# Gamma and beta sums of W2 split between VectorE and TensorE, with new first and last lists, in a four-layer graph network

### Which function is being tuned?

```python
h = relu(layernorm(x)); x = x + L0(h, adj)      # degree-normalised aggregation
h = relu(layernorm(x)); x = x + L1(h, adj)      # attention, two hops
h = relu(layernorm(x)); x = x + L2(h, adj)      # hypergraph convolutions
h = relu(layernorm(x)); x = x + L3(h, adj)      # softmax over nodes
# inside L2, H = 512 hidden features in HC = 4 chunks of 128:
h = relu(hypergraph_conv(x, adj, W1, b1))
h = layer_norm(h, gamma, beta)
y = hypergraph_conv(h, adj, W2, b2)
```

### Which lines change?

Per chunk of W2, VectorE multiplies by gamma (and by beta) and adds the chunks up, in `sum_w2`; TensorE then sums each of the two results over the partitions with one product of ones. `busy_clock` makes three identity products in place of four. ScalarE's `h3_mask` waits for one more semaphore, which the piece `h3m_lo_part` of the graph before sets. The opening lists of all engines are longer and in another order (VectorE's reaches the first step at graph 9, before 6; TensorE's and ScalarE's at 7, before 4; GpSimd's at 8, before 5), and the closing lists are in another order. The steps themselves are the same.

```diff
-WARM = 4
+WARM = 3
...
             def h3_mask(g):
                 first_use(act, g, mask_in, 16)
                 act.wait_ge(h3_done, g.n + 1)
+                wait(act, h3m_split, g.n)
...
             @once
+            def sum_w2():
+                dve.wait_ge(w2_in, 16 * 3)
+                for dst, factor in ((w2_mean, gamma_sb), (beta_w2, beta_sb)):
+                    dve.tensor_scalar(dst[:], w2_raw[:, 0, :], factor[:, 0:1], None, ALU.mult)\
+                        .then_inc(w2_centre, 1)
+                for c in range(1, HC):
+                    for n, (dst, factor) in enumerate(((w2_mean, gamma_sb), (beta_w2, beta_sb))):
+                        dve.wait_ge(w2_centre, 2 * c - 1 + n)
+                        dve.scalar_tensor_tensor(dst[:], w2_raw[:, c, :], factor[:, c:c + 1], dst[:],
+                                                 ALU.mult, ALU.add).then_inc(w2_centre, 1)
+
+            @once
             def scale_w2():
                 dve.wait_ge(w2_in, 16 * 3)
                 dve.wait_ge(scaled_products, 1)
                 dve.tensor_scalar(w2_mean[:], B3[:, 0:F], 1.0 / H, None, ALU.mult).then_inc(w2_centre, 1)
-                dve.wait_ge(w2_centre, 1)
+                dve.wait_ge(w2_centre, 2 * HC + 1)
...
             def beta_product():
                 pe.wait_ge(k2u_filled, 1)
-                pe.wait_ge(w2_in, 16 * 3)
-                group(B3[:, 0:F], [(gamma_sb[:, c:c + 1].to_broadcast([P, P]), w2_raw[:, c, :])
-                                   for c in range(HC)])
-                group(B3[:, F:2 * F], [(beta_sb[:, c:c + 1].to_broadcast([P, P]), w2_raw[:, c, :])
-                                       for c in range(HC)]).then_inc(scaled_products, 1)
+                pe.wait_ge(consts_done, 1)
+                pe.wait_ge(w2_centre, 2 * HC)
+                ones = ones_zeros[:, 0:1].to_broadcast([P, P])
+                group(B3[:, 0:F], [(ones, w2_mean[:])])
+                group(B3[:, F:2 * F], [(ones, beta_w2[:])]).then_inc(scaled_products, 1)
```

The start of VectorE's and TensorE's opening lists, where the pieces that the change names stand:

```diff
 VectorE
-                (mean0, 2), (edge_inv, 1), (stats1, 0), (mean1, 0), (edge_hi_part, 1), (h0_lo, 1), (degree, 3),
-                (edge_inv, 2), (degree_clamp, 3), (edge_hi_part, 2), (sum_bias, 0), (lo_k2u, 0), (h1_lo, 0),
-                (lo_k10, 0), (gb_lo_part, 1), (g2s_lo_part, 0), (si_add, 0), (stats0, 3), (node_inv, 0),
...
+                (mean0, 2), (s_sum, 0), (incidence, 2), (gb_lo_part, 0), (lo_k10, 0), (h0_lo, 1),
+                (fill_scores, 0), (stats1, 0), (edge_inv, 1), (edge_clamp, 2), (edge_hi_part, 1), (mean1, 0),
+                (degree, 3), (edge_inv, 2), (node_clamp, 0), (lo_k2u, 0), (h1_lo, 0), (stats0, 3),
+                (edge_hi_part, 2), (sum_w2, 0), (si_add, 0), (mean0, 3), (sum_bias, 0), (g2s_lo_part, 0),
...
 TensorE
-            opening = ((busy_clock, 0), (l0_transposes, 0), (l0_gates, 0), (l0_incidence, 0),
-                (score_products, 0), (l0_aggregate, 0), (l0_transposes, 1), (beta_product, 0),
-                (h1_transposes, 0), (l0_gates, 1), (l1_product2, 0), (l1_spread, 0), (l0_incidence, 1),
...
+            opening = ((busy_clock, 0), (l0_transposes, 0), (l0_incidence, 0), (l0_gates, 0),
+                (score_products, 0), (l0_transposes, 1), (l0_aggregate, 0), (h1_transposes, 0),
+                (l1_product2, 0), (l0_gates, 1), (l1_spread, 0), (l0_incidence, 1), (l0_aggregate, 1),
+                (l1_products10, 0), (l1_transpose, 0), (beta_product, 0), (l0_transposes, 2), (l1_hop1, 0),
```

More of the change, by code:

```diff
@@ L340, in _ @@
                 (load_w2, 0), (load_rows, 0), (load, 3), (load_bias, 0), (load_v, 0), (load_w1, 0),
-                (load_qk, 0), (load, 4), (load_mask, 0), (load, 5), (load, 6))
+                (load_qk, 0), (load, 4), (load_mask, 0), (load, 5), (load, 6), (load, 7), (load, 8))
             closing = ((store, -9), (store, -8), (store, -7), (store, -6), (store, -5), (store, -4),
@@ L349, in step @@
                         piece(g)
-            run_steps(step, G, opening, 7, 2, closing)
+            run_steps(step, G, opening, 9, 2, closing)
             for i in range(2):
@@ new lines, in _ @@
+            opening = ((edge_lo_part, 0), (rstd0, 0), (adj_lo_part, 0), (degree_scale, 0), (shift0, 0),
+                (rstd0, 1), (degree_scale, 1), (rstd0, 2), (shift0, 1), (x1_sum, 0), (adj_lo_part, 1),
+                (rstd1, 0), (shift1, 0), (degree_scale, 2), (edge_lo_part, 1), (shift0, 2), (x1_sum, 1),
+                (rstd0, 3), (edge_lo_part, 2), (adj_lo_part, 2), (x1_bias, 0), (degree_scale, 3), (x1_bias, 1),
+                (rstd1, 1), (shift0, 3), (shift1, 1), (x2_sum, 0), (x1_sum, 2), (rstd2, 0), (shift2, 0),
+                (adj_lo_part, 3), (rstd1, 2), (shift1, 2), (x2_sum, 1), (edge_lo_part, 3), (base_x, 0),
+                (rstd0, 4), (degree_scale, 4), (base_h2, 0), (base_x, 1), (shift0, 4), (x1_sum, 3),
+                (x1_bias, 2), (rstd2, 1), (shift2, 1), (rstd1, 3), (edge_lo_part, 4), (shift1, 3),
+                (base_beta, 0), (rstd0, 5), (x2_sum, 2), (degree_scale, 5), (rstd4, 0), (shift0, 5),
+                (adj_lo_part, 4), (hidden_scale, 0), (base_sum, 0), (base_x, 2), (edge_lo_part, 5),
+                (base_beta, 1), (x1_sum, 4), (rstd2, 2), (x1_bias, 3), (shift2, 2), (rstd1, 4), (shift1, 4),
+                (x1_bias, 4), (base_h2, 1), (adj_lo_part, 5), (x2_sum, 3), (rstd0, 6), (rstd3, 0), (shift3, 0),
+                (rstd4, 1), (hidden_scale, 1), (degree_scale, 6), (base_beta, 2), (shift0, 6), (base_h2, 2),
+                (base_x, 3), (rstd2, 3), (x1_sum, 5), (base_sum, 1), (shift2, 3), (base_sum, 2), (rstd0, 7),
+                (rstd1, 5), (h3m_lo_part, 0), (shift1, 5), (rstd4, 2), (edge_lo_part, 6), (x2_sum, 4),
+                (rstd3, 1))
@@ new lines, in _ @@
+            closing = ((hidden_scale, -6), (degree_scale, -1), (shift3, -7), (shift0, -1), (adj_lo_part, -2),
+                (rstd2, -4), (base_h2, -5), (base_beta, -5), (base_sum, -5), (x1_sum, -2), (shift2, -4),
+                (base_x, -4), (rstd1, -2), (shift1, -2), (x1_bias, -3), (h3m_lo_part, -7), (base_h2, -4),
+                (rstd4, -5), (edge_lo_part, -1), (base_beta, -4), (hidden_scale, -5), (x2_sum, -3),
+                (x1_bias, -2), (rstd3, -6), (rstd2, -3), (shift3, -6), (shift2, -3), (adj_lo_part, -1),
+                (base_x, -3), (x1_sum, -1), (rstd4, -4), (hidden_scale, -4), (base_beta, -3), (rstd1, -1),
+                (shift1, -1), (base_sum, -4), (h3m_lo_part, -6), (x2_sum, -2), (base_h2, -3), (rstd2, -2),
+                (rstd3, -5), (shift2, -2), (shift3, -5), (x1_bias, -1), (base_sum, -3), (base_beta, -2),
+                (rstd4, -3), (hidden_scale, -3), (rstd3, -4), (shift3, -4), (base_x, -2), (base_h2, -2),
+                (h3m_lo_part, -5), (base_sum, -2), (x2_sum, -1), (h3m_lo_part, -4), (rstd2, -1), (shift2, -1),
+                (rstd4, -2), (base_x, -1), (base_h2, -1), (hidden_scale, -2), (rstd3, -3), (shift3, -3),
+                (rstd4, -1), (hidden_scale, -1), (h3m_lo_part, -3), (rstd3, -2), (base_beta, -1), (shift3, -2),
+                (base_sum, -1), (h3m_lo_part, -2), (rstd3, -1), (shift3, -1), (h3m_lo_part, -1))
@@ L484, in step @@
                         piece(g)
-            run_steps(step, G, opening, 5, 0, closing)
+            run_steps(step, G, opening, 8, 0, closing)
         @block.scalar
@@ new lines, in _ @@
+            opening = ((adj_hi_copy, 0), (edge_columns, 0), (hi_gates, 0), (norm0, 0), (l0_copies, 0),
+                (edge_scale, 0), (s_hi_copy, 0), (gb_copy, 0), (hi_k10, 0), (norm0, 1), (agg_scale, 0),
+                (l0_copies, 1), (adj_hi_copy, 1), (adj_hi_copy, 2), (hi_k2u, 0), (norm1, 0), (h1_hi, 0),
+                (edge_scale, 1), (g2s_copy, 0), (hi_w1, 0), (norm0, 2), (gb_copy, 1), (scores, 0),
+                (agg_scale, 1), (s_hi_copy, 1), (transition, 0), (trans_copy, 0), (edge_scale, 2),
+                (q1_copy, 0), (l0_copies, 2), (norm0, 3), (norm1, 1), (adj_hi_copy, 3), (h1_hi, 1),
+                (s_hi_copy, 2), (gb_copy, 2), (g2s_copy, 1), (hi_w2, 0), (scores, 1), (agg_scale, 2),
+                (transition, 1), (trans_copy, 1), (norm2, 0), (l0_copies, 3), (q1_copy, 1), (norm1, 2),
+                (hi_mv, 0), (sh_hi_copy, 0), (h1_hi, 2), (g2s_copy, 2), (gb_copy, 3), (edge_scale, 3),
+                (scores, 2), (s_hi_copy, 3), (agg_scale, 3), (transition, 2), (hidden_relu, 0),
+                (trans_copy, 2), (norm0, 4), (q1_copy, 2), (norm2, 1), (l0_copies, 4), (norm1, 3),
+                (adj_hi_copy, 4), (sh_hi_copy, 1), (h1_hi, 3), (edge_scale, 4), (gb_copy, 4), (g2s_copy, 3),
+                (scores, 3), (agg_scale, 4), (adj_hi_copy, 5), (sz_hi_copy, 0), (transition, 3), (norm0, 5),
+                (s_hi_copy, 4), (trans_copy, 3), (hidden_relu, 1), (norm2, 2), (edge_scale, 5), (q1_copy, 3),
+                (l0_copies, 5), (norm1, 4), (sh_hi_copy, 2), (h1_hi, 4), (gb_copy, 5), (g2s_copy, 4),
```

(125 more changed lines are left out.)

122 lines of the change are left out of this document (19 added, 103 removed).

### What does the profiler show before the change?

One profiled execution on the slowest core, in us unless ns is written; L12 is line 12 of the kernel. 1 busy time (PEld: TensorE's weight loads), 2 busy tenths in 40 slices (PEclk: granted clock), 3 DMA queues, 4 the chain that ended last, 5 costly groups with the idle time before them and its releaser, 6 DMA issues.

```text
span 1535.1 us, 37432 instructions
## 1 busy us (share of the span) xinstructions
PE 1509.8 (98%) x9776; PEld 1340.5 (87%) x9776; DVE 1391.9 (91%) x6035; ACT 1257.9 (82%) x3723; POOL 1302.6 (85%) x2707
## 2 busy tenths in 40 slices
PE   7899999999999999999999999999999999999996
PEld 5788888888888888888888888888888888888885
DVE  5899999999999999999999999999999999999985
ACT  5788888888888888888888888888888888888874
POOL 3888888888888888888888888888888888888884
PEclk9999999999999999999999999999999999999999
DMA  5101111111111111111111111111111111111000
GB/s 151 29 29 40 35 32 37 37 32 33 42 32 32 42 32 33 41 34 32 37 37 32 35 40 32 32 43 32 32 43 32 32 37 37 32 36 39 31 12 21
DMA packets 78752, 57.02 MB, mean 37 GB/s; under 512 B 9168, under 2 KB 78160, under 8 KB 78544
## 3 DMA queue, kind: packets, MB, share of 16 engines
q1 hardware_dynamic: 78544, 54.63, 11.8%
HBM read 37.82 MB, written 16.78 MB: 36 GB/s over the span
## 4 chain that ended last, share of the span: by engine, by line
PE 96%; DVE 1%; SPq 1%; issue 1%; ACT 0%; DMA 0%; POOL 0%; DVEq 0%; ACTq 0%; POOLq 0%
PE bank L1051 88%; PE bank L1197 2%; PE bank L1131 2%; PE bank L1104 2%; PE bank L1215 1%; PE bank L1147 1%; PE bank L1152 1%; SPq L277 0%; DMA bk<-bk 0%; DVE w_lo L696 0%; DVE stats L776 0%; SPq L327 0%; SPq L330 0%; SPq L333 0%; DVE w L750 0%
## 5 line engine op out<-in xcount | busy, mean ns | idle before, releaser
L374 POOL TENSOR_TENSOR rstd<-mean_var,minus_half 128x1 f32<-128x1 f32 x640 | 348.6, 551 | 19.6 <-DVE mean_var L781 19.5
L539 ACT ACTIVATE h<-x,shift,rstd 128x256 f32<-128x256 f32 x384 | 229.6, 599 | 39.7 <-POOL shift L388 33.1
L1051 PE MATMUL bank<-w_hi,h1t_hi 128*128 128x258 f32 (+1 forms) x512 | 184.4, 360 | 1.2 <-DVE h1t_lo L878 1.2
L430 POOL TENSOR_TENSOR x<-hop_max,x1b 128x256 f32<-128x256 f32 x128 | 93.9, 734 | 97.8 <-DVE hop_max L918 97.8
L1051 PE MATMUL bank<-w_lo,h1t_hi 128*128 128x258 f32 (+1 forms) x512 | 174.7, 341 | 0.0
L1051 PE MATMUL bank<-w_hi,h1t_lo 128*128 128x258 f32 (+1 forms) x512 | 173.0, 338 | 0.0
L776 DVE BATCH_NORM_STATS2 stats<-x 128x6 f32<-128x256 f32 x384 | 160.9, 419 | 3.1 <-POOL x L405 2.3
L405 POOL TENSOR_TENSOR x<-agg_relu,x_in 128x256 f32<-128x256 f32 x128 | 94.3, 736 | 80.5 <-ACT agg_relu L574 80.4
L1051 PE MATMUL bank<-w_hi,sz_hi 128*128 128x256 f32 x512 | 153.2, 299 | 1.4 <-DVE sz_lo L934 1.4
L1051 PE MATMUL bank<-w_hi,sz_lo 128*128 128x256 f32 x512 | 143.4, 280 | 0.0
L1051 PE MATMUL bank<-w_lo,sz_hi 128*128 128x256 f32 x512 | 143.0, 279 | 0.0
(11 more groups left out here) (171 smaller groups left out, 6186.7 us busy)
## 6 DMA issues: line engine op xcount, KB each, us to landing
x_in<-x SPq DMA_DIRECT2D x128, 128.0 KB, 2.1
out<-y SPq DMA_DIRECT2D x128, 128.0 KB, 1.9
adj_t<-adj_tr SPq DMA_DIRECT2D x128, 64.0 KB, 1.9
adj_in<-adj SPq DMA_DIRECT2D x128, 64.0 KB, 1.8
w<-wk SPq DMA_DIRECT2D x3, 256.0 KB, 4.0
w<-w0t SPq DMA_DIRECT2D x2, 256.0 KB, 3.0
w_raw<-w2t SPq DMA_DIRECT2D x1, 512.0 KB, 4.1
w<-w1t SPq DMA_DIRECT2D x1, 512.0 KB, 7.2
```

The lines of the kernel that those rows point to most:

```text
L374: pool.tensor_tensor(r, mean_var[n][:, g.s, 1:2], minus_half[:], ALU.pow)\
L430: pool.tensor_tensor(x2[:, g.s, :], hop_max[:, g.s2, :], x1b[:, g.s2, :], ALU.add)\
L539: act.activation(dst, src, ACT.Relu, bias=shift[n][:, g.s:g.s + 1], scale=rstd[n][:, g.s:g.s + 1]).then_inc(done, 1)
L1051: mm = pe.matmul(dst, a, b, start=start and i == 0, stop=stop and i == len(pairs) - 1, skip_group_check=not (start and stop))
```

### How long did it take before?

| | us |
|---|---|
| median of 3 runs | 1540.11 |
| lowest to highest | 1539.43 to 1541.16 |
| profiled execution | 1536.87 |
| its span (first to last instruction) | 1535.1 |
| TensorE (PE) busy | 1509.8 (98% of the span) |
| VectorE (DVE) busy | 1391.9 (91%) |
| ScalarE (ACT) busy | 1257.9 (82%) |
| GpSimd (POOL) busy | 1302.6 (85%) |

### What happened to the run time?

Change in run time: +0.25%.

The changed kernel takes 1541.78 us (median of 20 runs, 1538.59 to 1544.28) against 1538.25 us of the kernel before in the same 20 comparisons; the ratio is 1.0025, 95% interval [1.0019, 1.0031]. It is slower, by 3.5 us between the medians and about 3.8 us by the ratio. The span of its profiled execution is 1540.0 us, 4.9 us above that of before; the execution itself took 1541.82 us.

What follows compares the result with a forecast made beforehand. TensorE sets the pace past the fill, so the fill decides: 4.2 - 2.4 - 1.3 leaves the first hop 0.5 us late, and 0.5 - 2.8 = -2.3 us. Predicted 1537.8 us, range 1533.5 to 1543.0.

Steps and rivals of the forecast that it cites:

- 4.3 us of freed TensorE work, 2.8 us regained by the longer lists: Fill, TensorE: removing two sums, less two new products, frees 4.3 us; later graphs regain an estimated 2.8 us in idle time.
- The transposes of h1 no longer wait for the sums: 1.3 us: Fill, TensorE: h1 complete at 18.47, its transposes waited until the sums ended near 19.8; removing them gains 1.3 us.
- The bias sum no longer blocks: 2.4 us; the chunk operations cost 4.2: Fill, VectorE: moving the 2.38 us load wait gains 2.4 us; eight chunk operations ahead of g2s_lo cost at most 4.2.
- One identity product less is soaked up: Fill, TensorE: one identity product less saves 1.6 us of engine time, but later loads and score products absorb most.
- Little from the drain: Last three graphs: their lists keep the same serial order, so little change was expected; no size given.
- The way to be slower: Fill: extra VectorE work delays first hops, idle TensorE stays at the lower clock (0.83), about 1544 us; slower given 0.17.

### Why was the prediction wrong?

Some names: h1 is the first graph's normalised input of the attention layer, h1t_lo the low part of its transpose, g2s_lo the low part of what the first of the two attention hops multiplies; both low parts are made by VectorE. "Late" is said of the result of the 65th graph, by one profiled execution, which is good to about 1 us.

**The main cause.** The sums of gamma and beta ran on TensorE for 4.8 us in a gap in which it had nothing else to do, and they were not on the path. The chain of the kernel before goes through the load of the bias, for which VectorE waited, and not through them:

```profile
14.27 5.95 DMA bk<-bk
20.24 0.44 DVE bk_sum L707
...
21.37 0.69 DVE w_lo L696
...
22.54 0.97 PE bank L1051 x6
```

Taking them out therefore freed no time on the path. It left the gap empty, with TensorE at the lower clock behind it, and put 2.98 us of operations on VectorE. With only the sums done the new way and all lists as before, the kernel took 1.0013 [1.0004, 1.0022] of the time before, and 1.0017 [1.0008, 1.0026] with VectorE's operations placed in its wait for the bias, so that the bias sum still started right behind its load (20.79 and 20.75 us). By these ratios between a half and two thirds of the measured 1.0025 [1.0019, 1.0031] comes with the sums, even when VectorE has room for them; the intervals are wide and overlap.

In the profile of the run with VectorE's operations in the wait, TensorE waited 3.54 us for h1, was granted 0.50 of its clock from 20 to 30 us (before 0.83), and the 65th result was 2.7 us late. Of that, 0.5 us is the load of the bias, which landed at 20.75 instead of 20.22; 0.7 the six products behind h1t_lo, at 0.42 us each instead of 0.28. W2 was scaled 1.6 us late (33.75), and the remaining 1.1 follow while the clock is down a second time, from 43.79 to 47.20 us, as it is not in the profile of before.

**The clock's share.** In the seven profiles in which TensorE's gap ahead of h1 was empty, it spent 13.7 to 23.9 of the first 51 us at 1.2 GHz; in the four in which the long sums or filler products stood there, 6.8 to 10.2. What that costs can be estimated from the executions themselves. The mean clock of the executions of the run with VectorE's operations in the wait was 0.9916, that of the kernel before beside it 0.9942. Among 32 executions of the unchanged kernel in one comparison, those at a mean clock of 0.992 took 1539.6 us on average and those at 0.996 took 1536.2, about 0.8 us per 0.001. By this slope the difference of 0.0026 is about 2 of the 2.4 us between the two means. That is a correlation, and a loose one (the three executions at 0.995 took 1539.0 us); the run that would raise the clock in the gap with the lists of before and VectorE free was not made. The Trainium skill, "TensorE: Matmul & The Clock Gate", section "HAM oscillation", tells of a kernel whose bursts of matmuls are parted by waits for loads: each wait throttles TensorE and the next burst starts at the low clock. The trace agrees, with products of 512 columns at 0.63 us behind the wait of 3.54 us, before 0.39.

**The new lists delay h1 too, and not by the clock; what that costs in the changed kernel is not shown.** With the sums as before, four identity products and the changed lists the kernel took 1.0020 [1.0011, 1.0028] at the mean clock of before (0.9945 against 0.9942). The order alone made h1 1.3 us late there (19.19 instead of 17.87): the second graph's transposes, now ahead of the first aggregate, waited 1.06 us for their input. But the long sums then stood behind a later piece of VectorE and held h1's transposes about 4 us more, which the changed kernel doesn't have. The two shares do not add: both delay the first hop of the first graph. With three filler products in TensorE's gap of the changed kernel the clock was back (0.88 from 10 to 20 us and 0.83 from 20 to 30), and TensorE instead waited 2.6 us for VectorE's g2s_lo; the ratio was 1.0018 [1.0009, 1.0027], not clearly better.

Point by point:

- *"4.3 us of freed TensorE work, 2.8 us regained by the longer lists."* This is the step that failed. The two products of ones took 1.0 us and not 0.5 (1.89 / 4 is the price of one), so some 3.8 us went; and freed work in a gap is only idle time: TensorE was busy 6.66 instead of 9.56 us from 10 to 20 us, waited 3.86 us for h1 there, and its whole busy time rose from 1509.8 to 1511.0 us. Nothing was regained: the first graph was already 2.65 us late behind its hops, not 0.5 (W2 scaled at 34.81 instead of 32.16), and the 65th result was 3.1 us late where -2.3 had been forecast.
- *"The transposes of h1 no longer wait for the sums: 1.3 us."* Wrong in sign, and not a gain on the path even where it came true. They came at 21.11 instead of 19.77 us, because the first aggregate moved from 14.00 to 16.27: the second transposes had been put ahead of it (1.4 us, as measured with the score products at the upper clock), and in this profile the score products took 3.6 instead of 1.9 us. With the lists of before and VectorE's operations in the wait the transposes did come 1.6 us sooner (18.21), and h1t_lo still came 0.5 us later, since it stands in VectorE's list behind the bias sum, whose load landed 0.5 us later.
- *"The bias sum no longer blocks: 2.4 us; the chunk operations cost 4.2."* The operations took 2.98 us, below the upper estimate. Of the 2.4 us at most 1.4 could be won by moving the wait alone, since the high part that h1t_lo needs was complete at 20.58 us and h1t_lo began at 21.98. Even these were not won: h1t_lo came at 22.25, and the bias sum now stood between it and g2s_lo.
- *"One identity product less is soaked up."* Right: with it put back the ratio was 1.0022 [1.0013, 1.0030].
- *"Little from the drain."* The profile loses 1.8 us there, but with the closing lists of before it was 1.0027 [1.0017, 1.0036], and the longer and the shorter drain occur with either lists. Right as far as shown.
- *The way to be slower* named what happened, first hops late behind VectorE and a lower clock; it was given 17% and 1544 us against the measured 1541.78. (Its 0.83 is a mean over a stretch with both levels; in the changed kernel that stretch had 0.67.) The base had been taken from three runs at 1540.11 us; over 20 it is 1538.25. That the measured time still lies inside the range of 1533.5 to 1543.0 is luck of that base.

**Open.** What of the measured 1.0025 is left beside the sums: which piece of the new opening lists costs most is not known, and restoring the order of four of them together gave 1.0024 [1.0014, 1.0033], no gain. And how much VectorE's operations cost in the changed lists: without six of the eight the ratio was 1.0010 [1.0000, 1.0019], better than the changed kernel's 1.0025 [1.0019, 1.0031], but the intervals touch.

### What carries over to other kernels?

Before counting work taken off the busiest engine as a gain, look at whether the chain goes through it and at what that engine waits for right behind it: here the chain went through a load, and the removed 4.8 us became a wait of 3.5 to 3.9 us for the same input, and the products behind the wait ran at half the clock. Work that fills a gap on TensorE can be worth its place for the clock alone, and work moved to an engine whose list is tight in the fill can have a price even if its busy share leaves room: in the changed kernel the moved operations and the bias sum held g2s_lo until 3.2 us later than before. Where two obstacles delay the same piece, taking one away shows little; test them singly in the old surroundings, not only in the new.

### What did the runs show of the hardware?

- An execution's time goes with its mean granted clock: in 32 executions of the kernel before, 1539.6 us at 0.992 and 1536.2 at 0.996, with scatter between, though in the traces the lower level occurs only in the first 51 and the last 20 us. A change of the fill by a few us must be read from many executions; single profiles of the same opening differed by 1.2 us in the steady part.
- In the changed kernel one GpSimd instruction on a single column (the second graph's shift) took 1.31 us, from 13.46 to 14.77, and the same instruction otherwise 0.26 to 0.29. In that time VectorE made a tensor_tensor of 1024 columns with both inputs in SBUF (13.48 to 14.72). It took 1.33 us in three other runs with such an operation beside it. With the sums as before in the changed lists TensorE waited 1.06 us for what follows from it. In the run that put back the closing lists the same shift took 0.27 us when it started at 13.14, outside of such an operation.
